# Per-head rows read from DRAM copies, with queries, keys and rules in four buffers and two heads prepared ahead

## What was changed

Once a batch, q, k and the mask rows are stored to three DRAM tensors, and the queue waits for these stores. Per head, `q4`, `M`, `rules` and `keys` are then loaded from DRAM, `q4` by one DMA where there were four, `rules` by two where there were four. `queries`, `keys` and `rules` have four buffers where they had two; `q4`, `M` and `q4m` stay as they were. `qx` of a head stands two heads before its scores where it stood one: those of heads 0 and 1 at (7, 2) and (7, 5) of the batch before, that of head 2 at (0, 2). GpSimd masks the second head of w = 7 between the second and the third of its scaling steps.

```diff
+PREPARES = ((2,), (3,), (4,), (5,), (6,), (7,), (), (H, H + 1))
+DEPTH = 4
...
+def prepares(kind, w):
+
+    scores, _, after = KINDS[kind]
+    return [divmod(n, H) for n in PREPARES[w % H] if (scores if n + H * (w // H) < H else after)]
...
-    (0, 0): [("AT", 6, 0, -1)], (0, 2): [("qx", 1, 0), ("v", 0, 0)], (0, 3): [("AT", 6, 1, -1)],
+    (0, 0): [("AT", 6, 0, -1)], (0, 2): [("qx", 2, 0), ("v", 0, 0)], (0, 3): [("AT", 6, 1, -1)],
...
-    (7, 5): [("AT", 5, 3, 0)], (7, 7): [("PV", 2, 0)],
+    (7, 5): [("AT", 5, 3, 0), ("qx", 1, 1)], (7, 7): [("PV", 2, 0)],
...
-        keys = sb("keys", [P, 2, T], F32R)
-        queries = sb("queries", [P, 2, SLOTS, T], F32R)
+        keys = sb("keys", [P, DEPTH, T], F32R)
+        queries = sb("queries", [P, DEPTH, SLOTS, T], F32R)
...
-        rules = sb("rules", [P, 2, T], BF16)
+        rules = sb("rules", [P, DEPTH // 2, 2, T], BF16)
+
+        q_rows = nc.dram_tensor("q_rows", (NB, HID, T), F32, kind="Internal").ap()
+        k_rows = nc.dram_tensor("k_rows", (NB, HID, 2, T), F32, kind="Internal").ap()
+        mask_rows = nc.dram_tensor("mask_rows", (NB, 3 * H * NE, T), BF16, kind="Internal").ap()
...
+            def rows_in(a, b, first, n, step=1):
+                return a[bass.ds(b, 1), first:first + n * step:step]
+
+            def load_masks(b, h):
 
                 for n in range(S):
-                    row = 3 * NE * h + NE * n
                     sp.dma_start(M[:, h % 2, n, :],
-                                 ohT[row:row + NE, :].rearrange("e (o t) -> e o t", o=1).broadcast_to((NE, D, T))
-                                 ).then_inc(masks_loaded[h % 2], 16)
+                                 rows_in(mask_rows, b, 3 * NE * h + NE * n, NE).rearrange("b e (o t) -> (b e) o t", o=1)
+                                 .broadcast_to((NE, D, T))).then_inc(masks_loaded[h % 2], 16)
...
+            def load_q4(b, h):
+
+                sp.dma_start(q4[:, h % 2, :], rows_in(q_rows, b, D * h, D).broadcast_to((HG, D, T))
+                             ).then_inc(q4_loaded[h % 2], 16)
...
+                def load_for_masking(rel, h):
+
+                    if rel == 0 or h >= 2:
+                        aux_is_full(sp, i, kind, ("qx", h - 2, rel))
+                    elif scores_:
+                        aux_is_full(sp, i, kind, ("qx", H - 2 + h, 0))
+                    load_q4(i + rel, h)
                     if h >= 2 or (rel == 1 and scores_):
                         sp.wait_ge(q_masked, (i + rel) * (2 * H) + 2 * (h - 1))
+                    load_masks(i + rel, h)
...
+                    if w == H - 2 and after:
+
+                        taken(sp, i, kind, ("q", KC - 1, 1))
+                        store_rows(q_rows, i + 1, qT[:], q_stored)
+                        taken(sp, i, kind, ("oT", 1))
+                        sp.dma_start(mask_rows[bass.ds(i + 1, 1)].rearrange("b r t -> (b r) t"), ohT[:]
+                                     ).then_inc(masks_stored, 16)
+                        sp.wait_ge(q_stored, (i + 1) * 16 + 16)
+                        sp.sem_inc(sp_passed, 1)
+                        sp.wait_ge(masks_stored, (i + 1) * 16 + 16)
+                        sp.sem_inc(sp_passed, 1)
+                    if w == H - 1 and after:
+
+                        sp.wait_ge(k_low, (i + 1) * KC + KC)
+                        sp.dma_start(k_rows[bass.ds(i + 1, 1)].rearrange("b (k p) l t -> p (b k) l t", p=P),
+                                     kT[:].bitcast(F32)).then_inc(k_stored, 16)
+                        sp.wait_ge(k_stored, (i + 1) * 16 + 16)
+                        sp.sem_inc(sp_passed, 1)
+                    for rel, h in prepares(kind, w):
+                        scores_are_past(rel, h)
+                        load_rules(i + rel, h)
+                        load_keys(i + rel, h)
+                    if w < H - 1:
+                        for rel, h in prepares(kind, w + 1):
+                            load_for_masking(rel, h)
+                    for rel, h in prepares(kind, w):
                         taken(sp, i, kind, ("qx", h, rel))
                         load_queries(h)
...
+                    if w == H - 1 and after:
+                        load_for_masking(1, PREPARES[0][0])
```

More of the change, by code:

```diff
@@ L276, in build @@
         masks_loaded = [sem("masks_loaded_even"), sem("masks_loaded_odd")]
-        rules_loaded = [sem("rules_loaded_even"), sem("rules_loaded_odd")]
+        rules_loaded = [sem(f"rules_loaded{k}") for k in range(DEPTH)]
         q4_loaded = [sem("q4_loaded_even"), sem("q4_loaded_odd")]
-        keys_loaded = [sem("keys_loaded_even"), sem("keys_loaded_odd")]
-        queries_loaded = [sem("queries_loaded_even"), sem("queries_loaded_odd")]
+        keys_loaded = [sem(f"keys_loaded{k}") for k in range(DEPTH)]
+        queries_loaded = [sem(f"queries_loaded{k}") for k in range(DEPTH)]
+        q_stored = sem("q_stored")
+        k_stored = sem("k_stored")
+        masks_stored = sem("masks_stored")
         k_low = sem("k_low")
@@ L316, in build @@
         pool_passed = sem("pool_passed")
+        sp_passed = sem("sp_passed")
         FIRST_DMAS, LATER_DMAS = 4, 5
-        MASKS, RULES, Q4, KEYS, QUERIES = 16 * S, 16 * 2 * S, 16 * HG, 16 * 2, 16 * 2 * SLOTS
+        MASKS, RULES, Q4, KEYS, QUERIES = 16 * S, 16 * S, 16, 16 * 2, 16 * 2 * SLOTS
         def rule_rows(a, n):
@@ L325, in build, with loads @@
         block = ctx.enter_context(nc.Block())
-        def loads(i, h, each):
-            return i * (each * H // 2) + each * (h // 2 + 1)
+        def loads(i, h, each, depth=2):
+            return i * (each * H // depth) + each * (h // depth + 1)
         def aux_is_full(eng, i, kind, item):
@@ L378, in load_gate @@
                              ).then_inc(gate_loaded, 16)
-            def load_masks(h):
+            def rows_in(a, b, first, n, step=1):
+                return a[bass.ds(b, 1), first:first + n * step:step]
+            def load_masks(b, h):
                 for n in range(S):
-                    row = 3 * NE * h + NE * n
                     sp.dma_start(M[:, h % 2, n, :],
-                                 ohT[row:row + NE, :].rearrange("e (o t) -> e o t", o=1).broadcast_to((NE, D, T))
-                                 ).then_inc(masks_loaded[h % 2], 16)
@@ L388, in load_rules @@
-            def load_rules(h):
-                first = 3 * NE * h
+                                 rows_in(mask_rows, b, 3 * NE * h + NE * n, NE).rearrange("b e (o t) -> (b e) o t", o=1)
+                                 .broadcast_to((NE, D, T))).then_inc(masks_loaded[h % 2], 16)
+            def load_rules(b, h):
                 for n in range(S):
[L392 to L406, removed]
+                    sp.dma_start(rules[rule_rows(h % 2, n), h % DEPTH // 2, :, :],
+                                 mask_rows[bass.ds(b, 1), 3 * NE * h:3 * NE * (h + 1)].rearrange(
+                                     "b (k e) t -> (b e) k t", e=NE)[:, n::2 - n, :]).then_inc(rules_loaded[h % DEPTH], 16)
@@ L407, in load_keys @@
+            def load_q4(b, h):
+                sp.dma_start(q4[:, h % 2, :], rows_in(q_rows, b, D * h, D).broadcast_to((HG, D, T))
+                             ).then_inc(q4_loaded[h % 2], 16)
+            def load_keys(b, h):
                 for r in range(2):
-                    sp.dma_start(keys[2 * D * r:2 * D * (r + 1), h % 2, :].bitcast(F32),
-                                 kT[rows, h // HG, :, :].bitcast(F32)).then_inc(keys_loaded[h % 2], 16)
+                    sp.dma_start(keys[2 * D * r:2 * D * (r + 1), h % DEPTH, :].bitcast(F32),
+                                 rows_in(k_rows, b, D * h, D).rearrange("b d p t -> (b d p) t")
+                                 ).then_inc(keys_loaded[h % DEPTH], 16)
@@ L414, in load_queries, with store_rows, scores_are_past @@
                     for r in range(2):
-                        sp.dma_start(queries[2 * D * r:2 * D * (r + 1), h % 2, s, :].bitcast(F32),
+                        sp.dma_start(queries[2 * D * r:2 * D * (r + 1), h % DEPTH, s, :].bitcast(F32),
                                      stage[D * s:D * (s + 1), r, :].rearrange("p (o t) -> p o t", o=1).broadcast_to(
-                                         (D, 2, T)).bitcast(F32)).then_inc(queries_loaded[h % 2], 16)
+                                         (D, 2, T)).bitcast(F32)).then_inc(queries_loaded[h % DEPTH], 16)
+            def store_rows(dst, b, src, sem_):
+                sp.dma_start(dst[bass.ds(b, 1)].rearrange("b (k p) t -> p (b k) t", p=P), src).then_inc(sem_, 16)
             def body(i, kind):
                 scores_, before, after = KINDS[kind]
-                def prepares(n):
-                    return scores_ if n < H else after
-                def masked_before(rel, h):
+                def load_for_masking(rel, h):
[4 more added lines that the diff above has]
+                    load_q4(i + rel, h)
                     if h >= 2 or (rel == 1 and scores_):
```

(52 more changed lines are left out.)

## The computation

```python
q = (hidden_states @ Wq).reshape(b, t, H, D).transpose(2, 0, 1, 3)      # H = 8, D = 32
k = (hidden_states @ Wk).reshape(b, t, H, D).transpose(2, 0, 1, 3)
logits = jnp.einsum('hbtd,dn->hbtn', q, Wgate)
w, idx = jax.lax.top_k(softmax(logits), K)                              # K = 2 of 4
...
mask = (rw != 0)
qe = einsum('hbtd,hde->hbte', q, Wq_exp)...  * mask[..., None]
ke = einsum('hbtd,hde->hbte', k, Wk_exp)...  * mask[..., None]
attn = softmax(einsum('rbqhd,rbkhd->rbhqk', qe, ke) / D ** 0.5)
o = einsum('rbthd,rbth->bthd', einsum('rbhqk,rbkhd->rbqhd', attn, ve), rw)
```

## Where the time went without the edit

| | |
|---|---|
| time, median of 3 runs | 1635.36 us (1630.25 to 1641.29) |
| profiled execution, its time and its span | 1636.58 us, 1634.7 us |
| TensorE matmuls, busy | 1318.3 us (81%) |
| VectorE, busy | 1181.2 us (72%) |
| ScalarE, busy | 983.0 us (60%) |
| GpSimd, busy | 763.7 us (47%) |
| the SyncE queue's DMA packets, share of 16 engines | 37.1% |
| mean granted TensorE clock | 0.904 |
| chain that ended last | PE 39%, SyncE's queue 24%, DVE 18%, issue 10%, DMA 4%, ACT 4% |

### Profiler output for the unedited kernel

How to read it: one execution, slowest core, us unless ns; L and a number is a source line. 1 busy time by engine, 2 the same in 40 slices (tenths; PEclk the granted TensorE clock), 3 DMA queues, 4 the chain that set the end, 5 groups by cost and what they waited for, 6 DMA issues and landing times.

```text
span 1634.7 us, 25054 instructions
## 1 busy us (share of the span) xinstructions
PE 1318.3 (81%) x7040; PEld 832.5 (51%) x7040; DVE 1181.2 (72%) x1831; ACT 983.0 (60%) x2612; POOL 763.7 (47%) x935
## 2 busy tenths in 40 slices
PE   4358887899779886898869997799877988789885
PEld 3125454556446554565535554465545655456563
DVE  1356796688768885787957887678876788678873
ACT  1156675666657665656647675566666666576670
POOL 0135445445535553553545464445544445364560
PEclk9569898999879987899988998899988999899997
DMA  4243334434244333433434442443334334344410
GB/s 134 54 104 87 72 87 97 94 71 114 47 104 94 89 96 77 92 81 75 101 78 91 94 101 64 104 94 76 98 70 94 83 89 104 64 92 94 110 34 16
DMA packets 101159, 139.74 MB, mean 85 GB/s; under 512 B 17160, under 2 KB 51080, under 8 KB 101008
## 3 DMA queue, kind: packets, MB, share of 16 engines
q1 hardware_dynamic: 100992, 137.90, 37.1%
q10 hardware_dynamic: 16, 0.02, 0.0%
HBM read 15.15 MB, written 4.21 MB: 12 GB/s over the span
## 4 chain that ended last, share of the span: by engine, by line
PE 39%; SPq 24%; DVE 18%; issue 10%; DMA 4%; ACT 4%; POOL 1%; DVEq 0%; ACTq 0%; POOLq 0%
PE aux L964 29%; PE scores L964 10%; SPq L415 6%; SPq L394 5%; DVE nmax L857 5%; SPq L395 5%; SPq L402 4%; DMA queries<-stage 4%; DVE probs L824 3%; ACT probs L648 2%; SPq L408 2%; DVE stats L735 1%; DVE xh L750 1%; DVE stage L897 1%; SPq L384 1%
## 5 line engine op out<-in xcount | busy, mean ns | idle before, releaser
L502 POOL TENSOR_SCALAR probs<-probs,coef 128x512 f32<-128x512 f32 x768 | 568.0, 761 | 545.5 <-DVE coef L819 545.5
L648 ACT ACTIVATE probs<-scores,nmax 128x512 f32<-128x512 f32 x1024 | 694.4, 693 | 176.5 <-DVE nmax L857 148.5
L857 DVE TENSOR_REDUCE nmax<-scores 128x2 f32<-128x1024 f32 x512 | 618.7, 1219 | 225.6 <-PE scores L964 217.9
L964 PE MATMUL scores<-keys,queries 128*128 128x512 f32 x1024 | 416.1, 494 | 133.6 <-DMA queries<-stage 98.7
L964 PE MATMUL aux<-ident,probs 128*128 128x128 f32 x3072 | 424.9, 293 | 25.9 <-DVE stage L897 10.0
L964 PEld LDWEIGHTS aux<-ident,probs 128*128 128x128 f32 x3072 | 377.6, 152 | 83.9 <-issue 41.3
L964 PEld LDWEIGHTS scores<-keys,queries 128*128 128x128 f32 x1024 | 177.7, 205 | 273.4 <-issue 202.8
L557 ACT ACTIVATE AT<-aux 128x512 f32<-128x512 f32 x256 | 154.2, 602 | 215.2 <-PE aux L964 213.7
L824 DVE SCALAR_TENSOR_TENSOR probs<-probs,coef 128x512 f32<-128x512 f32 x256 | 236.7, 925 | 5.8 <-POOL probs L502 5.8
L648 ACT ACTIVATION_READ_ACCUMULATOR probs<-scores,nmax 128x1 f32 x1024 | 215.9, 211 | 0.0
L516 POOL TENSOR_TENSOR q4m<-q,M 128x512 f32<-128x512 f32 x128 | 159.8, 1269 | 95.0 <-DMA M<-ohT 95.0
(11 more groups left out here) (125 smaller groups left out, 981.7 us busy)
## 6 DMA issues: line engine op xcount, KB each, us to landing
queries<-stage SPq DMA_DIRECT2D x512, 128.0 KB, 2.7
q<-qT SPq DMA_DIRECT2D x256, 64.0 KB, 2.2
M<-ohT SPq DMA_DIRECT2D x128, 128.0 KB
keys<-kT SPq DMA_DIRECT2D x128, 128.0 KB, 2.7
xn<-x SPq DMA_DIRECT2D x8, 512.0 KB, 4.6
rules<-ohT SPq DMA_DIRECT2D x256, 4.0 KB
xs<-x SPq DMA_DIRECT2D x8, 512.0 KB, 5.5
out<-xh SPq DMA_DIRECT2D x8, 512.0 KB, 3.6
```

The lines of the kernel that those rows point to most:

```text
L502: last = nc.gpsimd.tensor_scalar(e, e, coef[:, h % 2, t, s:s + 1], 1.0, ALU.mult, ALU.mult)
L648: e = nc.scalar.activation(probs[:, w % 2, t, s, :], tile[:, n, :], ACT.Exp, bias=nmax[:, w % 2, t, s:s + 1], accum_out=den[:, w % 2, t, s ...
L857: nc.vector.tensor_reduce(nmax[:, w % 2, t, s0:s0 + 2], tile[:], X, ALU.max, negate=True).then_inc(nmax_ready, 1)
L964: return nc.tensor.matmul(out_, lhs, rhs, start=start, stop=stop, **kw)
```

## Measured

Run time went up by 0.59%.

The changed kernel takes 1646.59 us (median of 15 runs, 1637.68 to 1656.28), the kernel before 1638.15 us in as many runs beside it: ratio 1.0059, 95% interval [1.0037, 1.0081]. It is slower, by 8.4 us, and by less than 1%, an outcome to which the forecast gave a chance of 0.15. The forecast was 1665 us: the direction is right, the time lies in the range, and the effect is about a third of the one that was forecast (8.4 against 27 us).

A forecast was written before the change was run, and what follows sets the result against it. The prediction saw TensorE held up by head preparation around a batch's end, about 9% of the time. Some 6 us a batch won against a longer batch end gave net 4 us lost, 8 times, about 30 us: 1665 us, range 1560 to 1730.

The forecast's parts named there:

- With four buffers, the waits of heads 1 and 2 go, about 6 us a batch: Heads 1 and 2: queries there a head early, TensorE's waits go, 3 us each, some 6 us a batch.
- `qx` of head 0 about 3 us later: Batch end: M and q4 loads estimated at 10 to 14 us per head, after a store; qx some 3 us later.
- Head 0's scores 4 us later: Batch end: loads, k store with its wait and 16 query issues share one queue; head 0's scores some 4 us later.
- A new stop of 5 to 10 us before `qx` of head 2: At (0, 2): head 2's mask load stands behind the queue's other work, so TensorE stops 5 to 10 us.
- 4 us a batch lost, 8 times, about 30 us: Net sum over the kernel: 4 us lost a batch, taken 8 times, about 30 us.
- The strongest way to the other side: DRAM loads use all DMA engines, land in 3 us; three stops vanish, 12 us a batch, about 1540 us.

## Looking back

### Why the time came out where it did

**The main cause.** The change contains one part that makes the kernel 9% faster and others that take all of it back. Loading M, the masks spread over partitions, from DRAM instead of SBUF, done alone in the kernel before, takes it to 1484.7 us (ratio 0.9112). The copies of M from SBUF had held up the one queue that issues all loads of a head: the small mask-row copies behind them took 550 us to issue over the run, and 157 us with M from DRAM. TensorE's waits for queries and for masked queries fell from 150.6 to 27.6 us with that. All that the change adds, two heads prepared ahead, q and k through DRAM, four buffers, brings the time back up by 162 us to 1646.6 (by 155 us if each is taken against the kernel before that ran beside it). Of the 161 us between the two traces, 123 are three waits of TensorE, for masked queries, for ScalarE and for queries (193.3 against 70.5 us), and 37 are its longer busy time (1314.6 against 1277.5 us) at a lower mean granted clock (0.897 against 0.942). The loss lies at the end of a batch: the last head of a batch is 11.7 us longer and the first of the next 8.1 us longer than with M from DRAM alone, as means over the six batches between the first and the last, and the first head of all ends 24.8 us later. The heads that preparing ahead was to speed up, the second and third of a batch, gain nothing by it: 14.4 and 22.8 us, against 14.6 and 22.9 with M from DRAM alone.

**Which parts take it back.** Three edits to the changed kernel show 105 of the 162 us. Loading the third head's queries to be masked and its masks ahead of the second head's query copies took it to 1585.0 us: the changed order put these loads behind sixteen query copies in one queue, and TensorE, in fixed order, stopped before it could fold the third head's queries, 6.2 us in the batch that was read. Copying keys from SBUF without the store of k took it to 1602.8 us, and giving the second head's folded queries a staging tile of their own to 1617.9 us: these two are the same stop from two ends, 10.07 us in the last head of the batch that was read, and each shortens that head by some 7 us. The store of k and its wait held the queue, so the first head's queries left the single staging tile late; ScalarE stood before that tile, with the exponentials behind it. All three together took 1541.1 us. Of the remaining 56 us, TensorE's wait for masked queries has a large part: it is 53.2 us there, and 17.0 with M from DRAM alone. What of it is due to q through DRAM, to two heads' loads standing in line or to the order of the rest was not separated.

**Step by step.** Two steps of the prediction failed: the loads from DRAM were given the time that M took from SBUF, so the 9% that lie in the new source stood in the sum at nothing; and the loss at the end of a batch was multiplied by eight. In these steps `q4` is a head's query rows, and `qx` the product that folds them.

- "With four buffers, the waits of heads 1 and 2 go, about 6 us a batch": right, 4.0 and 2.8 us. But the cause was not needed: M from DRAM in the old order gives the same (14.6 and 22.9 us). The rest of the change with M from SBUF gives it too (14.3 and 23.0 us). Each of the two is enough by itself, and their gains do not add.
- "`qx` of head 0 about 3 us later": wrong, by the size of a term. `q4` and M together were put at 10 to 14 us, from the 10 us that M held the queue in the trace of before and the fact that the new patterns go by fours as well. They were used 8.6 us after the first issue, behind a store of the mask rows that landed in 1.7 us, and `qx` stood 12.9 us after the mask rows were ready, where it was 13.9: 1 us earlier. The step that failed is the assumption that the same shape takes the same time from another source. In the run with only M from DRAM, M was used 5.2 us after its issue, against 11.6 us from SBUF.
- "Head 0's scores 4 us later": the size about right (they start 38.9 us after the mask rows were ready, where it was 33.3), the way only half. It was put down to issues in the queue, the k store and its wait among them. That store is where the delay starts: with keys from SBUF and no store, the stop is 0.90 us. But it acts through ScalarE, which the prediction did not have: the trace shows it waiting 9.59 us for the one staging tile and TensorE 10.07 us behind it. Two foldings within one head over one staging tile could be seen in the diff.
- "A new stop of 5 to 10 us before `qx` of head 2": right, 6.2 us, and the edit that moves its loads removes it.
- "4 us a batch lost, 8 times, about 30 us": the loss per batch is 2.9 us (195.3 against 192.5), near the 4, but partly by luck: M from DRAM alone takes 10.6 us a batch off the last head and the first, which was not in the sum, and the rest of the change puts 19.9 us back on them, more than was in it. The factor is wrong. Six batches lose the 2.9 us, 17.1 together. The first and the last win 14.6 and 8.0 us: in the first the second to fourth heads win more, and the last, with no next batch to prepare, is spared the longer last head and wins in its last two (21.0 and 15.8 us have become 15.5 and 13.2). The start, up to the end of the first head, loses 13.1. That makes 7.6 us in place of 30.
- The strongest way to the other side was named as loads from DRAM that land in 3 us and a time of 1540 us. That mechanism exists in kind, with masks that are used 5.2 us after their issue and a time of 1484.7 us when M alone comes from DRAM, but the change hides it behind its own new waits.

**The share of DMA engines.** In the kernel before, the 10.2 us behind the issue of M had a DMA share of 0.25, a quarter of 16 engines. The Trainium skill, page "DMA: Bandwidth & Descriptors", section "Why a DMA increments its semaphore by 16 and not by 1", says that a copy uses the largest number of engines, up to 16, that divides the slowest dimension of both its patterns, which makes four where one of them is four and the other 128. The 0.25 agrees with it. The rule gives the engines, not the time: with the same outer size and the source in DRAM the masks were used after less than half the time.

### What to carry to other kernels

When a change bundles a new source for a load with a new order of the work, price and run them apart: here the source was worth -9% and the rest of the change some +10% on top of it. A loss or gain per iteration is multiplied by the iterations that have it, with the first, the last and the start counted by themselves. And when preparation is moved a step ahead, walk the single issue queue and every single-buffered tile on the way in order: a store that the queue waits for, or one staging tile for two items, holds up an in-order engine that has other work behind it.

### What the runs showed of the hardware

- A pair of copies, 256 KB together, each of which spreads four rows of 1 KB over 128 partitions, was waited for until 11.6 us after its issue with the rows in SBUF, and until 5.2 us after it with the rows in DRAM. Why the source matters so much was not tried.
- Behind such a pair from SBUF, the queue takes longer to issue the next copies: three copies of 4 KB took 3.56, 3.27 and 2.16 us in the kernel before, against 0.58 to 0.67 us with M from DRAM, and in the changed kernel with M from SBUF a second pair took 6.97 us, where the first took 1.15.
- A store of 1 MB to DRAM that the queue waits for costs it 10.3 us in which it issues nothing; one of 96 KB held it 2 us.
- After TensorE's stop of 6.36 us in the kernel before, the granted clock of the next 3 us was 0.50 (1.2 GHz), and a pair of folding products took 1.07 us; after the stop of 2.01 us at the same place in the run with only M from DRAM it was 1.00 (2.4 GHz), and such a pair took 0.62 us.
